# Announced loop branches, computed registers, copies on GpSimd and an earlier addition in a selective-scan kernel

### What does this kernel compute?

```python
def _L0_attn_ref(x, ...):
    xn = (x - mu) * rsqrt(var + EPS) * norm_w + norm_b
    proj = einsum('bld,pd->blp', xn, x_proj_w)          # delta_r (128), B (64), C (64)
    delta = softplus(einsum('blr,dr->bld', delta_r, dt_proj_w) + dt_proj_b)
    A = -exp(A_log)
    def step(h, inp):
        dt, b, xt, c = inp
        h = exp(dt[..., None] * A) * h + dt[..., None] * b[:, None, :] * xt[..., None]
        y = einsum('bdn,bn->bd', h, c)
        return (h, y)
    ...
    return einsum('bld,od->blo', y + x * D_param, out_proj_w)
# _L0_ffn_ref: top 2 of 16 experts by a sigmoid router, two shared experts,
# each w2(gelu(x @ g + gb) * (x @ w1 + b1)) + b2;  x + shared + routed
xn = layernorm(x)
x = x + attn(xn) * silu(ffn(xn))
```

### What does the change do?

The loops over chunks and over the 10 routed iterations are written with `hint_back_edge=True` on GpSimd, ScalarE, VectorE and TensorE; the loop of SP stays as it was. VectorE computes three registers from the chunk's number instead of loading them from a table, and ScalarE needs none any more. Four copies go from ScalarE to GpSimd: the last column of each scan (`state`, every step), and once a chunk the finished output (`yprev`), the clearing of its buffer, and the combine weights (`Wc`). `y_add` stands after the first scan of a step instead of after the second. The waits follow: TensorE waits for `yprev` on a semaphore of its own.

```diff
 GpSimd
+            with nc.Fori(0, CHUNKS, engines=[pool.engine], hint_back_edge=True) as c:
...
-                            pool.wait_ge(scan_done, c * UNITS + i * (NPI * G) + (k * G + half * 2 + 2 + HEAD))
+                            wait_alone(pool, scan_done, c * UNITS + i * (NPI * G) + (k * G + half * 2 + 2 + HEAD))
+                            if half == 1:
+                                pool.tensor_copy(state[:, :, bass.ds(i * NPI + k, 1)], h[:, k % 2, :, T - 1:T])\
+                                    .then_inc(state_done, 1)
                             expand(ahead, half)
...
+                with nc.Fori(0, BPC, engines=[pool.engine], hint_back_edge=True) as i:
                     body(i, True)
-                with pool.Fori(BPC, ITERS - 1) as i:
+                wait_alone(pool, y_done, c * NS + HEAD)
+                y_old = yacc[:, bass.ds((c + 1) % 2, 1), :].rearrange("p o d -> p (o d)")
+                pool.tensor_copy(yprev[:], y_old).then_inc(yprev_done, 1)
+                wait_alone(pool, yprev_done, c + 1)
+                pool.tensor_copy(y_old, zero[:]).then_inc(yzero_done, 1)
+                pool.tensor_copy(Wc[:], W[:, bass.ds(c * TS, TS), :]).then_inc(wc_done, 1)
+                body(BPC)
+                with pool.Fori(BPC + 1, ITERS - 1) as i:
                     body(i)
 ScalarE
-                act.activation(state[:, :, bass.ds(n - 1, 1)], h[:, (w % 2), :, T - 1:T], ACT.Copy)\
-                    .then_inc(state_done, 1)
...
-            with act.Fori(0, CHUNKS) as c:
-                half_before = act.value_load(ctab_sb[0:1, bass.ds(c, 1), 2], min_val=0, max_val=1)
-                with act.Fori(0, BPC) as i:
+            with nc.Fori(0, CHUNKS, engines=[act.engine], hint_back_edge=True) as c:
+                with nc.Fori(0, BPC, engines=[act.engine], hint_back_edge=True) as i:
 VectorE
                 scan(0)
-                scan(1)
                 if not first:
                     y_add()
+                scan(1)
...
-            with dve.Fori(0, CHUNKS) as c:
-                begin = dve.value_load(ctab_sb[0:1, bass.ds(c, 1), 0], min_val=0, max_val=NS)
-                begin_next = dve.value_load(ctab_sb[0:1, bass.ds(c + 1, 1), 0], min_val=0, max_val=NS)
-                half = dve.value_load(ctab_sb[0:1, bass.ds(c, 1), 1], min_val=0, max_val=1)
-                with dve.Fori(0, BPC) as i:
+            with nc.Fori(0, CHUNKS, engines=[dve.engine], hint_back_edge=True) as c:
+                begin = (c % CPB == 0) * NS
+                begin_next = ((c + 1) % CPB == 0) * NS
+                half = c % 2
+                with nc.Fori(0, BPC, engines=[dve.engine], hint_back_edge=True) as i:
 TensorE
-                pe.wait_ge(ycopy_done, c * YC + 1)
+                pe.wait_ge(yprev_done, c + 1)
...
-            with pe.Fori(0, CHUNKS) as c:
+            with nc.Fori(0, CHUNKS, engines=[pe.engine], hint_back_edge=True) as c:
...
-                with pe.Fori(0, BPC) as i:
+                with nc.Fori(0, BPC, engines=[pe.engine], hint_back_edge=True) as i:
```

More of the change, by code:

```diff
@@ L53 @@
 NA = len(AS)
-YC = NA + 2
+YC = NA + 1
 FFN = 2 * SH * FT + TS
@@ L74 @@
     + [("down", s, q) for s in range(TS) for q in range(1 + SH * FT)]))}
-ACT_TAIL = {(0, 1): ["ycopy"], (0, 3): ["wcopy"], (0, 4): ["yturn"], (1, 2): ["wturn"], (1, 3): ["yzero"],
+ACT_TAIL = {(0, 4): ["yturn"], (1, 2): ["wturn"],
             (3, 3): [("out", 0)], (5, 1): [("out", 1)], (6, 2): [("out", 2)], (7, 3): [("out", 3)],
@@ L272, in build @@
         yzero_done = sem("yzero_done")
+        yprev_done = sem("yprev_done")
         yturn_done = sem("yturn_done")
@@ L525, in _ @@
             pool.wait_ge(dve_const, 1)
+            for done in (yzero_done, state_done):
+                pool.sem_inc(done, HEAD)
             with pool.Fori(0, CHUNKS * 2) as r:
@@ L555, in _ @@
                     expand(k, half)
-            with pool.Fori(0, CHUNKS) as c:
+            with nc.Fori(0, CHUNKS, engines=[pool.engine], hint_back_edge=True) as c:
                 def body(i, routed=False, last=False):
@@ L571, in body @@
                             gather(c * BPC + i + 1)
-                with pool.Fori(0, BPC) as i:
+                with nc.Fori(0, BPC, engines=[pool.engine], hint_back_edge=True) as i:
                     body(i, True)
-                with pool.Fori(BPC, ITERS - 1) as i:
+                wait_alone(pool, y_done, c * NS + HEAD)
[6 more added lines that the diff above has]
+                with pool.Fori(BPC + 1, ITERS - 1) as i:
                     body(i)
                 body(ITERS - 1, last=True)
+            pool.wait_ge(y_done, CHUNKS * NS + HEAD)
+            pool.tensor_copy(yprev[:], yacc[:, (CHUNKS - 1) % 2, :]).then_inc(yprev_done, 1)
             pool.wait_ge(yo_out, BLOCKS * 16 + HEAD)
@@ L603, in _ @@
             act.activation(A[:], A[:], ACT.Exp).then_inc(a_exp, 1)
-            for done, n in ((p1_act, 3), (yo_out, HEAD), (sc_done, HEAD), (yzero_done, HEAD), (relu_done, G),
-                            (state_done, HEAD), (ch_done, NA)):
+            for done, n in ((p1_act, 3), (yo_out, HEAD), (sc_done, HEAD), (relu_done, G), (ch_done, NA)):
                 act.sem_inc(done, n)
@@ L683, in extra @@
                     for what in ACT_TAIL.get((q, place), ()) if q is not None else ():
[L684 to L692, removed]
+                        if what == "yturn":
                             act.wait_ge(yturn_done, c + 1)
@@ L695, in extra @@
                                 .then_inc(ycopy_done, 1)
-                        elif what == "wcopy":
-                            act.activation(Wc[:], W[:, bass.ds(c * TS, TS), :], ACT.Copy).then_inc(wc_done, 1)
                         elif what == "wturn":
@@ L763, in _ @@
                     step(c, n, q % NPI, None, q, nxt=int(n == NS))
-            half = (CHUNKS - 1) % 2
-            act.wait_ge(y_done, CHUNKS * NS + HEAD)
-            act.activation(yprev[:], yacc[:, half, :], ACT.Copy).then_inc(ycopy_done, 1)
             act.wait_ge(yturn_done, CHUNKS + 1)
@@ L938, in z_add @@
                 if g == 0:
-                    dve.wait_ge(ycopy_done, c * YC + 2)
+                    dve.wait_ge(ycopy_done, c * YC + 1)
                 dve.scalar_tensor_tensor(zT[:, g, :], x0T[:, g, :], dpar[:, g:g + 1], yT[:, g, :],
@@ L1136, in s_part @@
                     last.then_inc(s_done, 1)
-            with pe.Fori(0, CHUNKS) as c:
+            with nc.Fori(0, CHUNKS, engines=[pe.engine], hint_back_edge=True) as c:
                 def turn_w():
                     pe.wait_ge(wc_done, c + 1)
-                    pe.wait_ge(ycopy_done, c * YC + 2)
+                    pe.wait_ge(ycopy_done, c * YC + 1)
                     for s in range(TS):
```

### Where does the old version spend its time?

How to read it: one execution, slowest core, us unless ns; L and a number is a source line. 1 busy time by engine, 2 the same in 40 slices (tenths; PEclk the granted TensorE clock), 3 DMA queues, 4 the chain that set the end, 5 groups by cost and what they waited for, 6 DMA issues and landing times.

```text
span 3886.3 us, 78280 instructions
## 1 busy us (share of the span) xinstructions
PE 3154.1 (81%) x18100; PEld 2221.5 (57%) x18100; DVE 3234.9 (83%) x3240; ACT 2928.1 (75%) x4881; POOL 2611.9 (67%) x1306
## 2 busy tenths in 40 slices
PE   6938879888898889888888889888988888888940
PEld 4636556656665556655665656555666566565620
DVE  5668889888888888888988898888988898888955
ACT  5817888788878878788878888788878887887831
POOL 1117777777777777677767777677767776777753
PEclk9959999999999999999999999999999999999975
DMA  5623342343333332333333332334233332333278
GB/s 192 246 87 113 114 132 81 106 127 114 112 88 114 121 127 77 114 116 114 107 92 123 116 125 85 109 113 138 79 104 113 113 125 83 114 124 131 74 262 305
DMA packets 195042, 479.01 MB, mean 123 GB/s; under 512 B 20179, under 2 KB 20691, under 8 KB 190603
## 3 DMA queue, kind: packets, MB, share of 16 engines
q1 hardware_dynamic: 183227, 438.49, 34.4%
q0 software_dynamic: 11600, 38.02, 3.2%
HBM read 393.58 MB, written 82.85 MB: 123 GB/s over the span
## 4 chain that ended last, share of the span: by engine, by line
PE 51%; DVE 17%; issue 12%; ACT 11%; DMA 3%; POOL 2%; DVEq 2%; ACTq 1%; SPq 0%; POOLq 0%
DVE h L955 13%; PE hT L1263 12%; PE hT L1268 7%; PE hT L1275 5%; PE FP L1233 5%; ACT dA L673 4%; ACT ch L679 4%; PE FP L1268 3%; PE FP L1217 2%; PE FP L1181 2%; PE FP L1134 2%; POOL dbx L547 2%; PE FP L1198 2%; PE FP L1219 2%; PE FP L1168 2%
## 5 line engine op out<-in xcount | busy, mean ns | idle before, releaser
L547 POOL TENSOR_TENSOR dbx<-spl,bbc 128x1024 f32<-128x1024 f32 x1028 | 2427.3, 2368 | 848.1 <-DVE h L955 832.1
L955 DVE TENSOR_TENSOR_SCAN h<-dA,state,dbx 128x512 f32<-128x512 f32 x2052 | 2539.1, 1271 | 441.8 <-ACT dA L673 389.9
L673 ACT ACTIVATE dA<-sp,A 128x512 f32<-128x512 f32 x2052 | 1392.1, 687 | 167.0 <-DVE h L955 125.2
L679 ACT ACTIVATE ch<-hT,cc 128x512 f32<-128x512 f32 x1536 | 1049.6, 683 | 499.3 <-PE hT L1263 418.6
L1263 PEld LDWEIGHTS hT<-eye_sb,h 128*128 128x128 f32 x6144 | 743.8, 146 | 656.5 <-ACT ch L679 256.1
L1263 PE MATMUL hT<-eye_sb,h 128*128 128x128 f32 x6144 | 986.4, 285 | 134.1 <-ACT ch L679 75.1
L1268 PE MATMUL hT<-eye_sb,ch 128*128 128x128 f32 x4096 | 649.3, 282 | 273.3 <-ACT ch L679 273.3
L1268 PEld LDWEIGHTS hT<-eye_sb,ch 128*128 128x128 f32 x4096 | 483.6, 143 | 525.0 <-ACT ch L679 495.8
L1275 PE MATMUL hT<-eye_sb,h 128*128 128x128 f32 x2048 | 348.1, 293 | 53.2 <-DVE h L955 29.2
L966 DVE SCALAR_TENSOR_TENSOR yacc<-hT,cc,yacc 128x512 f32 x512 | 371.9, 726 | 0.0
L1219 PE MATMUL FP<-wgu,xgT 128*128 128x512 f32 x640 | 329.2, 596 | 0.0
(11 more groups left out here) (201 smaller groups left out, 2146.9 us busy)
## 6 DMA issues: line engine op xcount, KB each, us to landing
bbc<-bt_scratch SPq DMA_DIRECT2D x516, 256.0 KB, 4.0
wgu<-in_ew SPq DMA_DIRECT2D x194, 512.0 KB, 3.5
wd<-in_ew SPq DMA_DIRECT2D x89, 512.0 KB, 3.8
y_scratch<-yo SPq DMA_DIRECT2D x80, 256.0 KB, 2.0
spl<-u_scratch SPq DMA_DIRECT2D x36, 256.0 KB, 3.2
sp<-d_scratch SPq DMA_DIRECT2D x36, 256.0 KB, 3.3
f_scratch<-xn SPq DMA_DIRECT2D x9, 1024.0 KB, 6.1
s_scratch<-s_sb SPq DMA_DIRECT2D x9, 1024.0 KB, 6.0
```

Of the source, the lines that this page charges most:

```text
L547: pool.tensor_tensor(dbx[:, k % 2, at, :], spl[:, at, :], bbc[:, k, :].unsqueeze(1).to_broadcast([P, 2, T]), ALU.mult).then_inc(dbx_done, 1)
L673: act.activation(dA[g % 2][:], sp[:, g, :], ACT.Exp, scale=A[:, g, bass.ds(m, 1)])\
L679: act.activation(ch[:, s - 1, :], hT[0 if s == 3 else s - 1][:], ACT.Copy, scale=cc[:, bass.ds(c * TS + s, 1), bass.ds(n - 1, 1)]).then_in ...
L955: dve.tensor_tensor_scan(h[:, k % 2, g, :], dA[g % 2][:], dbx[:, k % 2, g, :], state[:, g, bass.ds(begin_next if nxt else begin + n, 1)], ...
```

### How fast was the old version?

| | |
|---|---|
| time, median of 3 runs | 3893.38 us (3882.65 to 3895.77) |
| profiled execution | 3888.09 us, span 3886.3 us |
| TensorE matmul busy | 3154.1 us, 81% |
| VectorE busy | 3234.9 us, 83% |
| ScalarE busy | 2928.1 us, 75% |
| GpSimd busy | 2611.9 us, 67% |
| chain that ended last | PE 51%, DVE 17%, issue 12%, ACT 11% |

### What was expected?

The prediction took VectorE to set the pace in the scan stage, idle mostly until ScalarE's next exponential. From 3893 us it took 26 (edges) and 25 (copies), the addition cancelling: 3842 us, between 3800 and 3885.

### Did it help?

The kernel now needs 0.83% more time.

| | before | after |
|---|---|---|
| time, median of 4 runs each | 3890.16 us (3882.65 to 3895.77) | 3924.47 us (3913.31 to 3925.39) |
| ratio | 1 | 1.0083 [1.0057, 1.0109] |
| profiled execution | 3888.09 us | 3913.31 us |

What follows compares the result with a forecast made beforehand.

Steps and rivals of the forecast that it cites:

- a gain at the seven chunk edges: Chunk edges: announcing the branch back and computing the registers removes about 3.7 us at each of seven, 26 us in all.
- Computed registers: Chunk edges: computing registers instead of loading them, counted with the announced branch in the 26 us gain, without its own size.
- The copies: Scan steps: state copies leave ScalarE for GpSimd; of 101 us (197 ns in 512 steps) a quarter, 25 us, is gained.
- The moved addition: Scan steps: TensorE's bank back about 1.25 us earlier, VectorE waiting about 0.9 us where transposes are slow; counted as cancelling.
- the step that the prediction looked at: Scan step near 2030 us: transposes run from 2029.31 to 2030.37, so the moved addition would hold VectorE about 0.9 us.
- The named way to the other side: Routed iterations: the moved addition waits 0.9 us in each of 80, 72 us, giving 3939 us; slower had chance 0.07.

### Why was the prediction wrong?

The prediction was 3842 us; the time is 3924.47 us, 34 us above the kernel before. **The main cause: the change announces the branch of the short 10-iteration loops, and that costs 74 us.** With those four loops plain and all the rest of the change kept, the kernel took 3850.68 us. The other parts together thus gained 39 us against the kernel before (3890 us), and the announcement turned that into a loss.

**The step that failed: announcing the branches was counted as a gain at the seven chunk edges (26 us) and at no cost elsewhere.** An edge is VectorE's way from the last operation of a chunk to the first scan of the next. The prediction saw that ScalarE stands about 3.8 us at an edge on the way back over a long body, and it read the cause rightly: with only the loops over chunks announced, the kernel before fell to 3871.26 us, 16 us less, and the mean edge from 5.53 to 3.01 us. But it treated the eight announced loops as one thing. The short loop's branch had been cheap (56 ns on VectorE), so there was nothing to gain on it, and announcing it did two kinds of harm:

- VectorE stops once a chunk for 4.79 to 5.97 us behind the 10-iteration loop, in the written-out steps, 42.6 us in the run, waiting for no engine; ScalarE and TensorE wait for it, and TensorE's granted clock goes to the lower level while it is idle. With VectorE's short loop alone made plain, the time fell to 3878.82 us, by 46 us. The stop is bound to a place in the code: it came ahead of VectorE's instruction 384, counted in the trace, in the changed kernel, and also where one announcement fewer stood ahead, so that another operation had that number. With 8 or 24 instructions that nothing needs put ahead of the loops it vanished (3882.86 and 3881.66 us, one execution each).
- The announcement of the long loop lost nearly all its effect at the edge. At the edge near 2000 us ScalarE's idle time was 3.77 us before, 1.05 with the long loops alone announced, 0.41 in the changed kernel with its short loops plain, and 2.98 with both announced. So the gain counted first, 26 us, came out as 6.8 us at the seven edges and 1.1 in the iterations right behind them.

What VectorE waits for at the stop is, as far as the traces show it, its own code: in three kernels with the short loops announced, an 8 KB transfer of code starts 1.71 to 1.82 us ahead of the end of each of 24 stops, and where 8 or 24 instructions put ahead took the stop away such a transfer comes some 6 us earlier. Why the announcement makes the code come late was not shown; that it holds a piece of code in place of the next one is a guess that fits. The Trainium skill, "Runtime: NRT & Kernel Launch", section "Instruction fetch mechanics", says that the instruction memory of most engines is two blocks of code, that it is filled ahead in sequence only, and that a taken branch out of the two blocks waits for a fetch. The traces agree that code arrives in transfers of its own (125 packets of about 8 KB and 90 of about 16 KB in the changed kernel).

Point by point, the rest:

- **Computed registers were counted as part of the gain.** Alone they cost: with only VectorE's three registers computed, the kernel before took 3909.28 us, 22 us more. The values are worked out again in the scans that use them (192 more register operations of 50 ns), and from the last copy of one of the 10 iterations to the next scan it takes 0.93 us instead of 0.71; the nine later iterations of all chunks became 12 us longer by it, and where the rest arises is open. In the changed kernel that way takes 0.97 us and these iterations together became 20.5 us longer, in place of the gain; with the long loops announced, the short ones plain and the registers loaded from the table again they took 1920.4 us, as before (1919.9). This term had the wrong sign.
- **The copies were to give 25 us, a quarter of their 101 us on ScalarE.** Moved alone they gave 9 (3874.21 against 3883.06 us). The sign was right and the size not: in the nine later of a chunk's 10 iterations, which hold 36 of its 64 state copies, only 3 us came off.
- **The moved addition was to gain and lose alike, since it gives TensorE its bank back earlier and waits for slow transposes.** Alone it gained 28 us (3861.98 us). Its wait for transposes does exist, 51.5 us in the changed kernel's run and 0.69 us in the step that the prediction looked at. It cost nothing that shows: with the addition alone moved it was 47.5 us, and the nine later iterations took 1919.5 us against 1919.9. So it neither gained nor lost there, as forecast. The 28 us came from another place: the order of VectorE's operations. In the written-out steps another addition, `zT`, stood behind `y_add` and met GpSimd's 2.36 us multiplication, which made it 2.43 us long instead of 0.73. With `zT` merely put ahead of `y_add`, and `y_add` where it was, the kernel took 3853.16 us.
- **The named way to the other side, 3939 us through the moved addition's waits, came close in its time and was wrong in its cause:** with the addition put back the changed kernel got slower, 3933.89 us.

The parts, measured alone, nearly add up: -28 (addition), -9 (copies), -16 (long loops) and +22 (registers) give -31 us, and together, with the short loops plain, they gave -39. An edge is shorter there, 1.65 us where neither VectorE nor ScalarE loads registers any more against 3.01 with the long loops alone announced, 9.5 us over the seven. The +74 of the short loops is the difference from there to the changed kernel, and not a sum of parts.

### What carries over to other kernels?

Announce a loop's branch one loop at a time and measure each: where the body is long and the engine stands several us at the way back it pays (16 us here), but on a short loop whose branch takes 56 ns there is next to nothing to gain, and here it cost 74 us, part of it as a stop far behind the loop. An engine that stops in straight code with "issue" as the only reason, at the same instruction in every pass, is a sign to look for a transfer of code that lands just ahead of its end, and to shift the code by a few instructions and see whether the stop goes away. And before VectorE's operations are reordered, look which of them run beside GpSimd: an operation with two inputs in SBUF that starts just behind a long GpSimd instruction can take three times as long, and swapping it with one that reads PSUM cost nothing here.

### What did the runs show of the hardware?

- An announcement can slow down code that the branch doesn't lead to: 4.8 to 6.0 us once a chunk, 43 instructions behind the end of the loop, and gone when the loop's first instruction moves from number 254 to 262.
- With the long loop announced, the unannounced branch of the short loop inside gets dearer: 123 ns instead of 56 on VectorE, 104 instead of 45 on ScalarE. With both announced it is 61 and 49.
- A stop that waits for code shows in the DMA records: an 8 KB packet of code starts 1.71 to 1.82 us ahead of the end of each of 24 stops.
- Of VectorE and GpSimd the one that starts later waits, where both work from SBUF: `zT` took 2.43 us behind the multiplication and 0.73 ahead of it, and the multiplication 2.36 us without and 2.78 with `zT` ahead. The Trainium skill, "SBUF — State Buffer", section "SBUF: two separate sides", says that the two share a pair of ports as an exclusive lock, held for a whole instruction by whichever starts first, also for a VectorE operation with two SBUF inputs against a GpSimd operation that reads SBUF. The traces here agree, in both directions.
- A releaser in the trace can be the wrong one: in the changed kernel 40.2 us of VectorE's idle time ahead of its scans are put down to GpSimd's state copy. The counts that the scans wait for need only the copies of two steps earlier, and the scans start 0.93 to 0.94 us after their own exponential begins, while the copy ended 0.07 to 0.22 us ahead of them; in the kernel before, where ScalarE is named, the first scan of a step starts 0.93 us after its exponential too (median). It is ScalarE that they wait for.
